# Separate buffers and an earlier load for the last two residual chunks of an attention kernel

### What is the reference?

```python
xn = group_norm(x)
sw = softmax over the rows r of (scaled row-0 queries @ keys)       # weight of each row
Q = (xn @ Wq) * scaling * sw ;  K = xn @ Wk ;  V = xn @ Wv
QK = einsum('brihd,brjhd->bhij', Q, K)    # summed over all rows
attn = softmax(QK)
out = x + einsum('bhij,brjhd->brihd', attn, V)
```

### What was edited?

Chunk 7 of the residual gets a new buffer in the columns of EXTRA that belong to the transposed tiles XT 2 and 3, and chunk 6 takes the buffer in EXTRA that chunk 7 had; each buffer is then filled once in each half. Both are loaded ahead of V and the other chunks: in the first half once V is stored, in the second half once all projections are done. Since XT 2 and 3 are occupied in the first half, the second half's tiles 2 and 3 are loaded only after chunks 6 and 7 have been stored.

```diff
-        XO = XO + [EXTRA[:, at_tq + 4 * 4 * EH:at_tq + 4 * 4 * EH + HW]]
+        XO = XO + [EXTRA[:, at_tq + 4 * 4 * EH:at_tq + 4 * 4 * EH + HW], EXTRA[:, HW:2 * HW]]
...
-        X_AT = [0, 1, 2, 3, 4, 5, 0, 6]
+        X_AT = list(range(NRC))
...
-            for b in range(4):
-                if b == 2:
-                    for k in range(2):
-                        sp.wait_ge(s_vs[k], V_STORED)
-                load_xt(1, b // 2, b % 2, b)
+            for b in range(2):
+                load_xt(1, 0, b, b)
+            for k in range(2):
+                sp.wait_ge(s_vs[k], V_STORED)
...
             for h in range(2):
                 if h:
+                    for k in (6, 7):
+                        sp.wait_ge(s_out[k], 32)
+                    for b in range(2, 4):
+                        load_xt(1, b // 2, b % 2, b)
                     with sp.Fori(1, TURNS[1]) as t:
                         for b in range(4):
                             sp.wait_ge(s_pj[1], (4 * t + b - 3) * (CI // SI[1]))
                             load_xt(1, 2 * t + b // 2, b % 2, b)
-
-                    sp.wait_ge(s_out[X_AT[7]], 32)
+                    sp.wait_ge(s_pj[1], NG[1])
+                load_x(h, 6)
+                load_x(h, 7)
                 for n in range(NV):
                     sp.wait_ge(s_qk[h], n + 1)
                     load_v(h, n)
                     load_x(h, n)
-                load_x(h, 7)
                 for n in range(NRC):
                     if n + NV < NRC:
                         sp.wait_ge(s_av[h], 2 * closes[n] + 2)
                         load_v(h, n + NV)
                     store_out(h, n)
-                    if n == 1:
-                        sp.wait_ge(s_out[0], 32 * fill(X_AT, h, 0))
-                        load_x(h, 6)
```

More of the change, by code:

```diff
@@ L226, in row_column_attention @@
         s_vl = [sem(f"v_loaded{k}") for k in range(NV)]
-        s_xl = [sem(f"residual_loaded{k}") for k in range(HALF + 1)]
+        s_xl = [sem(f"residual_loaded{k}") for k in range(NRC)]
         s_av = [sem(f"attended_psum{h}") for h in range(2)]
@@ L231, in row_column_attention @@
         s_lo = [sem(f"low_part_added{h}") for h in range(2)]
-        s_out = [sem(f"out_stored{k}") for k in range(HALF + 1)]
+        s_out = [sem(f"out_stored{k}") for k in range(NRC)]
         def when(eng, s, value):
@@ L428, in _ @@
                     store_out(h, n)
-                    if n == 1:
-                        sp.wait_ge(s_out[0], 32 * fill(X_AT, h, 0))
-                        load_x(h, 6)
-            for k in range(HALF + 1):
-                sp.wait_ge(s_out[k], 32 * 2 * X_AT.count(k))
+            for k in range(NRC):
+                sp.wait_ge(s_out[k], 64)
         @block.gpsimd
```

### Where does the old version spend its time?

How to read it: one execution, slowest core, us unless ns; L and a number is a source line. 1 busy time by engine, 2 the same in 40 slices (tenths; PEclk the granted TensorE clock), 3 DMA queues, 4 the chain that set the end, 5 groups by cost and what they waited for, 6 DMA issues and landing times.

```text
span 659.4 us, 14354 instructions
## 1 busy us (share of the span) xinstructions
PE 520.1 (79%) x4984; PEld 427.6 (65%) x4984; DVE 435.9 (66%) x981; ACT 253.2 (38%) x555; POOL 226.1 (34%) x231
## 2 busy tenths in 40 slices
PE   0040399898449999999998999946799989999960
PEld 0030188897335666665667998836799989998850
DVE  3899847899907666666664668803677772668840
ACT  0030246688116555555552114411455550114320
POOL 1010123588204333333331004804466660005840
PEclk9995557899569999999999999989699997999985
DMA  8992005689957879889998999999877722999999
GB/s 281 412 434 93 0 21 162 179 229 249 255 156 206 265 223 261 229 250 233 236 211 219 317 269 292 250 275 283 250 239 239 241 83 93 300 254 272 272 280 254
DMA packets 207258, 152.82 MB, mean 232 GB/s; under 512 B 170032, under 2 KB 190064, under 8 KB 206448
## 3 DMA queue, kind: packets, MB, share of 16 engines
q1 hardware_dynamic: 204960, 151.02, 81.5%
q10 hardware_dynamic: 2256, 1.23, 0.7%
HBM read 95.60 MB, written 56.62 MB: 231 GB/s over the span
## 4 chain that ended last, share of the span: by engine, by line
PE 64%; DVE 15%; DMA 6%; SPq 5%; POOL 3%; issue 2%; ACTq 1%; ACT 1%; POOLq 0%; DVEq 0%
PE PS L1023 9%; PE PS L992 7%; PE PS L993 7%; PE PS L994 7%; PE PS L995 7%; PE PS L996 7%; DVE EXTRA L599 6%; DMA BIG<-in_x 4%; DVE EXTRA L705 3%; PE PS L1052 3%; PE PS L1054 2%; PE PS L1053 2%; PE PS L1055 2%; PE PS L1056 2%; DVE BIG L693 2%; PE PS L871 2%
## 5 line engine op out<-in xcount | busy, mean ns | idle before, releaser
L462 POOL TENSOR_TENSOR BIG<-EXTRA,BIG 128x192 f32 (+1 forms) x144 | 106.5, 740 | 168.3 <-ACT BIG L532 168.3
L766 DVE TENSOR_TENSOR EXTRA<-PS,SW 128x192 f32<-128x192 f32 (+1 forms) x144 | 73.2, 508 | 96.2 <-ACT BIG L546 95.8
L992 PE MATMUL PS<-WP,EXTRA 128*128 128x384 f16 (+1 forms) x384 | 111.1, 289 | 22.1 <-DMA EXTRA<-xt_scratch 12.4
L993 PE MATMUL PS<-WP,EXTRA 128*128 128x384 f16 (+1 forms) x384 | 111.2, 290 | 0.0
L994 PE MATMUL PS<-WP,EXTRA 128*128 128x384 f16 (+1 forms) x384 | 111.1, 289 | 0.0
L995 PE MATMUL PS<-WP,EXTRA 128*128 128x384 f16 (+1 forms) x384 | 111.0, 289 | 0.0
L996 PE MATMUL PS<-WP,EXTRA 128*128 128x384 f16 (+1 forms) x384 | 110.9, 289 | 0.0
L470 POOL TENSOR_TENSOR BIG<-BIG,EXTRA 64x512 f32<-64x512 f32 x42 | 53.2, 1266 | 139.3 <-DVE BIG L838 138.0
L1023 PE MATMUL PS<-BIG,EXTRA 128*128 128x256 f16 x768 | 89.1, 279 | 13.0 <-DVE BIG L838 11.1
L1023 PEld LDWEIGHTS PS<-BIG,EXTRA 128*128 128x128 f16 x768 | 76.1, 100 | 25.2 <-issue 14.1
L453 POOL TENSOR_TENSOR BIG<-EXTRA,BIG 128x1024 f16<-128x1024 f32 x24 | 53.0, 2211 | 74.0 <-ACT BIG L503 73.8
(11 more groups left out here) (155 smaller groups left out, 916.3 us busy)
## 6 DMA issues: line engine op xcount, KB each, us to landing
EXTRA<-xt_scratch SPq DMA_DIRECT2D x48, 512.0 KB, 3.7
BIG<-in_x SPq DMA_DIRECT2D x6, 3072.0 KB, 21.2
EXTRA<-xt_scratch SPq DMA_DIRECT2D x48, 256.0 KB, 3.9
v_scratch<-EXTRA SPq DMA_DIRECT2D x32, 384.0 KB, 4.2
BIG<-v_scratch SPq DMA_DIRECT2D x16, 768.0 KB, 6.7
BIG<-in_x SPq DMA_DIRECT2D x14, 768.0 KB, 9.5
out_x<-BIG SPq DMA_DIRECT2D x14, 768.0 KB, 7.0
xt_scratch<-BIG SPq DMA_DIRECT2D x12, 512.0 KB, 3.3
```

Source lines behind the costliest of these rows:

```text
L462: pool.tensor_tensor(QA[:, :, bass.ds(SI[h] * n + low, SI[h])], TQ[h][g % 4], QA[:, :, bass.ds(SI[h] * n, SI[h])], ALU.subtract).then_inc( ...
L766: v.tensor_tensor(TQ[h][g % 4].rearrange("p (m d) i -> p m d i", d=D), ps[:, :, 0:EH].rearrange("p i (m d) -> p m d i", d=D), swv.unsqueez ...
L992: mm(po, xh0, WP[:, 0, 0, wc], start=True, stop=False)
L993: mm(po, xh0, WP[:, 1, 0, wc], start=False, stop=False)
```

### What were the times without the change?

| what | value |
|---|---|
| median of 3 runs | 654.88 us (654.37 to 658.42) |
| the profiled execution's own time | 661.25 us |
| span of its profile | 659.4 us |
| TensorE busy (matmul) | 520.1 us, 79% |
| VectorE busy | 435.9 us, 66% |
| ScalarE busy | 253.2 us, 38% |
| GpSimd busy | 226.1 us, 34% |
| DMA traffic | 152.82 MB, mean 232 GB/s; 170,032 of 207,258 packets under 512 B |
| load of a residual chunk's first 768 KB, issue to landing | 9.5 us (median of 14) |
| store of a chunk's first 768 KB, issue to landing | 7.0 us (median of 14) |
| load of a transposed tile (512 KB and 256 KB), issue to landing | 3.7 and 3.9 us |

### Faster or slower?

Faster: a run takes 1.0% less time than it did.

The changed kernel took 649.42 us (median of 4 runs, 648.19 to 650.38) against 655.57 us (median of 4, 654.37 to 658.42): a ratio of 0.990, 95% interval 0.986 to 0.994, or about 6 us less. The profiled span fell by more, from 659.4 to 646.4 us, because the profiled execution of before, at 661.25 us, was itself about 6 us above its median. So the size of the gain is taken from the medians, and the two traces serve to locate it.

The account below looks back on a forecast made before the run. The prediction took the DMA engines as the limit in both halves around the change. From 654.9 us it subtracted 8 us for the second half and 7 us for the first, giving 640 us, range 632 to 648.

Parts of the forecast that it names:

- 8 us from the second half: Second half: chunks 6 and 7, 2.36 MB or about 8.5 us of transfer, move into the idle DMA stretch; 8 us gain.
- 7 us from the first: First half: last store at 459 us and group 4 at 463.5 us, against 470.7 us before; 7 us gain.
- the starting point: First half, before: group 4 at 464.3 + 6.4 = 470.7 us, with four groups of about 1.6 us each after chunk 6's store.
- the tile's arrival: First half: two transposed tiles wait for the last store, put at 459 us, and take about 4.5 us to arrive.
- The way to the other side: First half's last store stays near 468 us, tiles arrive at 472.5 us, 2 us late; second half gives nothing: 657 us.

### Why was the forecast too low: half right, half wrong in sign?

The forecast was 640 us, 15 us less than before: 8 us from the second half and 7 us from the first. Measured were 649.42 us against 655.57 us. The second half gave what was forecast; the first half gave nothing and took some back.

**The main cause, the second half (right, in mechanism and size).** The gain comes from moving 2.36 MB of residual loads into the stretch from about 542 to 553 us, where the DMA engines had stood idle. With this part of the change alone the kernel took 647.24 us against 655.07 us, 7.8 us less, ratio 0.988 (0.984 to 0.993). From 545 to 555 us the two kernels show it (the row of before, then the row of the changed kernel; stretch: length, busy time and instructions of PE, PEld, DVE, ACT, POOL; granted clock, DMA share, GB/s):

```profile
545.00:555.00 10.00, 9.74 (x87) 9.44 (x88) 0.85 (x3) 0.30 (x1) 0.20 (x1) 0.71 0.01 2
```

```profile
545.00:555.00 10.00, 10.00 (x103) 9.83 (x102) 2.07 (x6) 0.32 (x1) 0.00 (x0) 0.83 0.92 188
```

The DMA rate rose from 2 to 188 GB/s while the logits, which need no transfer, were running. What did not bring the gain is the removal of VectorE's wait on chunk 6, though that wait stood on the chain of waits: with buffers of their own, but the loads left behind the others, the two chunks gave 656.94 us against 655.07 us, no gain, although VectorE waited for no residual load (8.7 us in this half before) and TensorE was done at 631.04 us. The last store had only to wait longer in a full queue, until 656.4 us. In that variant from the second logits to the end took 112.3 us; with the loads ahead, 101.5 and 102.6 us. The forecast's term of 8 us, taken from bytes (2.36 MB at 0.277 MB per us), agrees with the 7.8 us by the medians. The profiles differ by more, by 10 to 13 us, and a part of that is the rate. The trace of before took 104.7 us for its 28.31 MB (0.270 MB per us from 554.74 to 659.4 us); the changed kernel moved the 25.95 MB that were left after 553.32 us at 0.279, so the rate accounts for some 3 us between those two profiles. Why the rates differ is not shown.

Nearly all packets of that stretch are small: 49,920 of 51,977 are under 512 B. The Trainium skill, "DMA: Bandwidth & Descriptors", section Specifications, asks for at least 512 B for a transfer at line rate. This case agrees in direction: the input's load at the start of the changed kernel, in packets of 22 KB on average, reached 432 GB/s in a slice of the profile's page, these stages 0.27 to 0.28 MB per us, that is 270 to 280 GB/s. No run here changed the packets' size alone.

**The first half (wrong: a gain of 7 us was forecast, a loss measured).** With the first half's part of the change alone the kernel took 660.66 us against 655.07 us, 5.6 us more, ratio 1.007 (1.004 to 1.010). The changed kernel, which has both parts, took 649.42 us, 2.2 us more than the second half's part alone; these two overlap in their ranges. The forecast let TensorE go on with its fifth group of projections (group 4) at 463.5 us instead of 470.7 us. Counted from the first logits that is 112.5 us instead of 119.7 us; measured were 117.6 us in the changed kernel and 115.3 us before. So both steps of the sum failed.

The first is the starting point. I let ScalarE, no longer bound to chunk 6's store, take four groups of projections early and counted those four as 6.4 us of TensorE's time. But in the kernel before TensorE had already computed them, ahead of that store: four groups fit in its banks. It needed only one group emptied to go on. ScalarE's and TensorE's rows of before (start us, duration us, what):

```profile
464.29 0.86 ACT L546 CAST BIG<-PS 128x384 f16<-128x384 f32 x2 [13.58 <-DMA out_x<-BIG]
...
466.27 0.32 PE PS L992
```

So group 4 started at 466.27 us, two us after the store landed, and not at the 470.7 us that the sum took: 4.4 us of the forecast gain had never been there to win. In the changed kernel ScalarE did get its early start, and then stood idle, because TensorE had nothing to compute on:

```profile
453.86 0.86 ACT L546 CAST BIG<-PS 128x384 f16<-128x384 f32 x2 [15.33 <-DMA out_x<-BIG]
...
469.99 0.48 ACT L546 CAST BIG<-PS 128x384 f16<-128x384 f32 x1 [11.87 <-PE PS L996]
```

What ScalarE won (464.29 to 453.86 us, or 8.4 us counted from the first logits) was worth nothing where the next group hung on a tile.

The second step is the tile's arrival. I put the last store's landing at 459 us, since chunk 6's wait would no longer delay the stores, and the tile at 463.5 us. The tile's load took the 4.5 us that I gave it, but it was issued only when the store had landed, at 461.88 us, and TensorE went on at 466.57 us. Counted from the first logits, the last store landed after 112.8 us; the forecast had 108 us, and in the kernel before it was 117.3 us (issued at 461.40 us, with 6.9 us to land). VectorE's wait had gone, but the stores stood in the same full queue, behind loads that had been moved ahead of them. GpSimd finished the last chunk at 440.0 us, and its store was issued from 454.16 us on (start us, duration us, what):

```profile
438.74 1.27 POOL EXTRA L470
...
454.92 6.89 DMA out_x<-EXTRA
```

That the wait for the two tiles is what cost the first half its gain was tested: with tiles 2 and 3 of that turn not loaded at all, and tile 1 read again in their place, the changed kernel took 641.26 us instead of 649.42 us, and TensorE resumed 105.9 us after its first logits. The 641.26 us are 6.0 us under the second half's part alone, close to the 7 us that the forecast had promised for this half. That run carries 1.57 MB less, but from TensorE's resumption to the second logits it was no faster than the changed kernel (79.3 against 78.3 us): the gain lies in the wait for the tiles.

**The way to the other side that the forecast named** was that the last store stays late, that the tiles then arrive 2 us late, and that the second half gives nothing. The last store did not stay at 468 us, it landed at 461.8 us. In the changed kernel TensorE still resumed 2.3 us late, because before it had resumed sooner than the forecast had counted. The second half gave its 8 us, because its queue had an idle stretch to move bytes into. The first half's had little: ahead of the first V load, issued at 359.91 us, the DMA share was already 0.67 from 350 to 355 us and 0.94 from 355 to 360 us before.

**What stays open.** The first half's part alone measured 5.6 us slower (interval 0.4 to 1.0%), while the traces show 2 to 4 us for that stretch (196.2 us against 192.1 to 194.3 us in three kernels with the old first half). The rest may lie in the spread of single executions (the kernel before ranged from 652.16 to 659.40 us) and was not pursued.

### What carries over to other kernels?

Where a queue of transfers is full to the end, as here, a wait for one of its loads need not be worth its length: ask which bytes can move into a stretch where the queue is idle, and count those. A buffer borrowed from the next stage's inputs makes that stage start behind the last user of the buffer, so compare the time at which the next stage's compute engine resumes, not the time at which one of its helpers does. And before counting work as won, see whether the kernel before had already done it and only held it in its banks.

### What did the runs show of the hardware that was not expected?

The time that the sync engine's queue shows for issuing a DMA says more of the queue than of the issue. In the kernel before, two issues of the same loop (line 397, then line 399; start us, duration us) read:

```profile
360.86 0.42 SPq L397 DMA_DIRECT2D BIG<-in_x  x1
361.33 8.51 SPq L399 DMA_DIRECT2D BIG<-in_x  x1
```

The second carries half the bytes of the first (384 KB against 768 KB) and took 8.51 us instead of 0.42, with three large transfers just ahead of it; all through the full stretches the last issue of each chunk lasts 2 to 8 us, against 0.3 to 0.4 us where the queue is empty (0.34 us for the second half's first V load, at 554.74 us). In this kernel a row of long issues thus went with a full queue.

Also, TensorE's granted clock followed its idle time: between 450 and 465 us the changed kernel's TensorE did nothing and the granted clock stood at 0.50 of full speed, that is at 1.2 GHz. It was still there when the tile arrived, and came to 0.90 in the stretch from 470 to 475 us:

```profile
465.00:470.00 5.00, 3.43 (x22) 3.26 (x23) 0.00 (x0) 0.01 (x1) 0.00 (x0) 0.50 1.03 405
470.00:475.00 5.00, 5.00 (x57) 4.94 (x55) 3.16 (x5) 2.67 (x6) 2.04 (x3) 0.90 0.58 196
```

Before, with 9.7 us of idle time, it also fell to 0.50 and read 0.78 from 470 to 475 us, so the longer wait cost no more clock than the shorter one.
